# The eighth sequence's work between its two attentions, placed beside the seventh sequence's second attention

### Which function is being tuned?

```python
def _L0_attn_ref(x, w_qkv, w_out, b_out):
    ...
    attn_num = jnp.exp(jnp.einsum('bhqd,bhkd->bhqk', q_rot, k_rot) / scale)
    attn_den = jnp.exp(jnp.einsum('bhqd,bhkd->bhqk', q, k) / scale)
    attn_den = jnp.sum(attn_den, axis=-1, keepdims=True)
    attn = attn_num / attn_den
    causal = jnp.tril(jnp.ones((c, c), jnp.float32))[None, None]
    attn = jnp.where(causal == 0, 0.0, attn)
    y = jnp.einsum('bhqk,bhkd->bhqd', attn, v)
    y = y.transpose(0, 2, 1, 3).reshape(b, c, d)
    return y @ w_out.T + b_out

def _L0_ffn_ref(x, ...):
    ...
    x = x + mla_attention(rmsnorm(x, norm1_w), Wq, Wdkv, Wuk, Wuv, Wo, ln_g, ln_b)
    x = x + moe(rmsnorm(x, norm2_w), gate_w, gate_b, W1, b1, W2, b2)
    return x

x = L0_attn_x                                  # (8, 1024, 256)
x = x + _L0_attn_ref(_layernorm(x, axis=-1), ...)
x = x + _L0_ffn_ref(_layernorm(x, axis=-1), ...)
```

### What was edited?

The loop ends one sequence earlier. A new list for sequence 6 keeps the first attention of 7 as it was and mixes `project_second` of 7, its first group load and the maxima of its first group into the second attention of 6. `finish(6)` goes into the second attention of 7. The tensors that both sequences would use at once are doubled for sequence 7: its residual `xs` and its `zs` lie in two quarters of `plain`, which only the first attention uses, its `xn` (with the latent in it) is `y0`, and its second attention's values are in `vs[0]`, the first attention's. The load of sequence 7's residual waits for the last product of its first attention, and no longer for the rows of the sequence before. The places not shown only call the new helpers (`xs_of`, `zs_of`, `xn_of`, `latn_of`, `latt_of`, `vs_of`) where the tensors stood.

```diff
--- before.py
+++ after.py
@@ -220,12 +220,19 @@
             + second_attention(0, merged(project_first(2), [(3 * NSTEP, ("group", 0, 0, 2))])))
 
 
+def items_of_last():
+
+    groups = [(0, ("group", 0, 1, 1)), (NSTEP, ("group", 0, 2, 1)), (2 * NSTEP, ("group", 0, 3, 1)),
+              (3 * NSTEP, ("group", 1, 0, 0))]
+    beside = merged(project_second(1), [(3 * NSTEP + 1, ("group", 1, 0, 1))], maxima(0, 1, 3 * NSTEP + 5))
+    return (attention(0, 1, merged(finish(-1), project_second(0), groups, maxima(0, 0, 3 * NSTEP + 3)))
+            + second_attention(0, beside))
+
+
 def items_of_end():
 
     alone = lambda part: [x for _, x in part]
-    before, later = parted(project_second(0))
-    return (alone(merged(finish(-1), before)) + [("group", 1, 0, 0)] + alone(merged(later, maxima(0, 0, 2)))
-            + second_attention(0, []) + alone(finish(0)))
+    return second_attention(0, finish(-1)) + alone(finish(0))
 
 
 def items_of_all():
@@ -236,8 +243,8 @@
         return [x for x in items if 0 <= x[-1] < B]
 
     first = items_of_start()
-    items = first + [x for b in range(B - 1) for x in placed(items_of_loop(), b)]
-    return items + placed(items_of_end(), B - 1), len(first)
+    items = first + [x for b in range(B - 2) for x in placed(items_of_loop(), b)]
+    return items + placed(items_of_last(), B - 2) + placed(items_of_end(), B - 1), len(first)
 
 
 class Plan:
@@ -352,6 +359,8 @@
         vs = [sb(f"vs{a}", [P, TT, HEADS, HD + 1]) for a in range(2)]
         plain = sb("plain", [P, 2, 2, GROUP * T], BF16)
         turned = sb("turned", [P, 2, 2, GROUP * T], BF16)
+
+        xs_last, zs_last = (plain[:, i, 1 - i, :].bitcast(F32).rearrange("p (t d) -> p t d", t=TT) for i in range(2))
         x_plain = plain[:, 0, 0, :].bitcast(F32).rearrange("p (t d) -> p t d", t=TT)
         prob = sb("prob", [P, 2, GROUP * HALF])
         o_sb = sb("o_sb", [P, 2, HALF])
@@ -360,8 +369,6 @@
         stats = sb("stats", [P, TT, 6])
         mv = sb("mv", [P, TT, 2])
         t8 = sb("t8", [P, 6, TT])
-        xn_flat = xn[:].rearrange("p t d -> p (t d)")
-        latn, latt = xn_flat[:, 0:T], xn_flat[:, T:2 * T]
         maxes = sb("maxes", [P, GROUP * TT])
         mrow = sb("mrow", [GROUP * TT, 2, P])
         mpart = sb("mpart", [GROUP * TT, PARTS, P], BF16)
@@ -436,6 +443,24 @@
             def starts(item):
                 return plan.at[item] < early
 
+            def xs_of(q):
+                return xs_last if q == B - 1 else xs
+
+            def zs_of(q):
+                return zs_last if q == B - 1 else zs
+
+            def xn_of(q):
+                return y0 if q == B - 1 else xn
+
+            def latn_of(q):
+                return xn_of(q)[:].rearrange("p t d -> p (t d)")[:, 0:T]
+
+            def latt_of(q):
+                return xn_of(q)[:].rearrange("p t d -> p (t d)")[:, T:2 * T]
+
+            def vs_of(a, q):
+                return vs[0 if q == B - 1 else a]
+
             def xin_of(q):
                 return xs if q < 2 else x_plain
 
@@ -492,13 +517,16 @@
                                 filled(sp, turn)
                             sp.dma_start(xin_of(q)[:, :, :], x_of(q)).then_inc(x_landed, 16)
                         elif kind == "residual":
+                            if q == B - 1:
+
+                                sp.wait_ge(pv_done, plan.pv[("pv", 0, NALL - 1, q)] + 1)
                             turn = plan.last_before(lambda k: k[0] == "turn" and k[1] == "xt0" and k[3] < 2, item)
                             filled(sp, turn)
                             prior = plan.last_before(lambda k: k[0] == "rows", item)
-                            if prior:
+                            if prior and q < B - 1:
 
                                 sp.wait_ge(rows_out, 48 * (plan.rows[prior] + 1))
-                            sp.dma_start(xs[:], x_of(q)).then_inc(residual_landed, 16)
+                            sp.dma_start(xs_of(q)[:, :, :], x_of(q)).then_inc(residual_landed, 16)
                         elif kind == "table":
 
                             prior = plan.last_before(lambda k: k[0] == "cosine", item)
@@ -562,11 +590,11 @@
                             rows_q = rows[0:B * T].rearrange("(b t p) c -> b p t c", b=B, p=P)
                             rows_q = rows_q[q]
                             wait_normed(sp, 2, q)
-                            sp.dma_start(rows_q[:, :, 0:D], xn[:]).then_inc(rows_out, 16)
+                            sp.dma_start(rows_q[:, :, 0:D], xn_of(q)[:]).then_inc(rows_out, 16)
                             sp.wait_ge(onehot_ready, plan.pick[("pick", q)] + 1)
                             sp.dma_start(chosen[q],
                                          onehot[:]).then_inc(rows_out, 16)
-                            sp.dma_start(rows_q[:, :, D:2 * D], xs[:]).then_inc(rows_out, 16)
+                            sp.dma_start(rows_q[:, :, D:2 * D], xs_of(q)[:, :, :]).then_inc(rows_out, 16)
 
                     sp.wait_ge(s_const, 16 * (len(consts) + len(late_consts)))
                     for i in range(2):
...
                                 wait_normed(pe, 2, q)
                             else:
-                                last_ot = plan.last_before(lambda k: k[0] == "ot" and k[1] == 1, key)
+                                last_ot = plan.last_before(lambda k: k[0] == "ot" and k[1] == 1 and k[4] == q, key)
                                 pe.wait_ge(t_drained, plan.bank[last_ot] + 1)
-                            src = lambda t: xn[:, t, c * P:(c + 1) * P]
+                            src = lambda t: xn_of(q)[:, t, c * P:(c + 1) * P]
                         slot = take(key)
                         for t in range(TT):
                             last = nc.tensor.transpose(slot[:, t * P:(t + 1) * P], src(t), idf[:])
...
@@ -781,7 +809,7 @@
                             for j in range(GROUP):
                                 last = nc.tensor.matmul(
                                     o_bank[32 * j:32 * j + HD + 1, lo - half * HALF:HALF],
-                                    vs[a][:, kb, GROUP * g + j, :],
+                                    vs_of(a, q)[:, kb, GROUP * g + j, :],
                                     prob[:, plan.pv[item] % 2, j * HALF:j * HALF + w],
                                     start=kb == 0, stop=closes(s), tile_position=(0, 32 * j))
                             last.then_inc(pv_done, 1)
...
```

More of the change, by code:

```diff
@@ L612, in turn @@
                             wait_normed(pe, 3, q)
-                            src = lambda t: latn[:, t * P:(t + 1) * P]
+                            src = lambda t: latn_of(q)[:, t * P:(t + 1) * P]
                         else:
@@ L640, in project @@
                             if a == 1 and tensor == "k":
-                                pairs = [(wuk_sb[:, blk * P:(blk + 1) * P], latt[:, cols])]
+                                pairs = [(wuk_sb[:, blk * P:(blk + 1) * P], latt_of(q)[:, cols])]
                             elif a == 1:
@@ L692, in _ @@
                                 wait_drained(pe, ("turn", "lt", 0, q))
-                                token_rows(item, lambda c, t: latt[:, t * P:(t + 1) * P], [wuv_sb[:]], D)
+                                token_rows(item, lambda c, t: latt_of(q)[:, t * P:(t + 1) * P], [wuv_sb[:]], D)
                         elif kind == "op":
@@ L872, in _ @@
                             pool.wait_ge(residual_landed, 16 * (plan.residual[item] + 1))
-                            nc.gpsimd.tensor_tensor(xs[:], xs[:], bout_sb[:].unsqueeze(1).to_broadcast([P, TT, D]),
+                            nc.gpsimd.tensor_tensor(xs_of(q)[:, :, :], xs_of(q)[:, :, :], bout_sb[:].unsqueeze(1).to_broadcast([P, TT, D]),
                                                     ALU.add).then_inc(bias_added, 1)
@@ L900, in token_stats @@
                             dve.wait_ge(x_landed, 16 * (plan.getx[("getx", q)] + 1))
-                        src = {0: lambda t: xin_of(q)[:, t, :], 1: lambda t: xs[:, t, :], 2: lambda t: zs[:, t, :],
-                               3: lambda t: latn[:, t * P:(t + 1) * P]}[which]
+                        src = {0: lambda t: xin_of(q)[:, t, :], 1: lambda t: xs_of(q)[:, t, :],
+                               2: lambda t: zs_of(q)[:, t, :],
+                               3: lambda t: latn_of(q)[:, t * P:(t + 1) * P]}[which]
                         for t in range(4 * part, 4 * part + 4):
@@ L949, in norm @@
                             for t in tiles:
-                                ins = nc.vector.tensor_scalar(zs[:, t, :], xs[:, t, :], mv[:, t, 0:1],
+                                ins = nc.vector.tensor_scalar(zs_of(q)[:, t, :], xs_of(q)[:, t, :], mv[:, t, 0:1],
                                                               t8[:, 2, t:t + 1], ALU.subtract, ALU.mult)
@@ L957, in norm @@
                             for t in tiles:
-                                ins = nc.vector.tensor_scalar(xn[:, t, :], zs[:, t, :], t8[:, 4, t:t + 1], None, ALU.mult)
```

(18 more changed lines are left out.)

### What does the profiler show before the change?

One profiled execution on the slowest core, in us unless ns is written; L12 is line 12 of the kernel. 1 busy time (PEld: TensorE's weight loads), 2 busy tenths in 40 slices (PEclk: granted clock), 3 DMA queues, 4 the chain that ended last, 5 costly groups with the idle time before them and its releaser, 6 DMA issues. The chain is left out here.

```text
span 4427.3 us, 57113 instructions
## 1 busy us (share of the span) xinstructions
PE 3675.9 (83%) x21642; PEld 1753.0 (40%) x21642; DVE 2153.8 (49%) x3706; ACT 2391.2 (54%) x3642; POOL 376.9 (9%) x276
## 2 busy tenths in 40 slices
PE   4878888888788878887988788879887567599999
PEld 1223333333333334333433343334333323467776
DVE  4431566355635673566446744574455564322222
ACT  1887853875387637763786377636864114011111
POOL 1000000000001000100010000000000000322222
PEclk8999999999999999999999999999999779699999
DMA  5435323532262216222632253224321021311111
GB/s 120 97 76 91 72 49 75 122 70 51 61 136 60 61 51 133 64 65 50 132 64 63 59 123 69 68 59 106 84 51 40 29 58 31 123 49 50 50 48 41
DMA packets 184795, 321.04 MB, mean 73 GB/s; under 512 B 27822, under 2 KB 61871, under 8 KB 183280
## 3 DMA queue, kind: packets, MB, share of 16 engines
q1 hardware_dynamic: 175952, 291.43, 29.7%
q0 software_dynamic: 8576, 25.96, 1.9%
HBM read 215.73 MB, written 101.98 MB: 72 GB/s over the span
## 5 line engine op out<-in xcount | busy, mean ns | idle before, releaser
L842 ACT ACTIVATE prob<-slot 128x1024 f32<-128x1024 f32 (+2 forms) x1280 | 1189.2, 938 | 1226.0 <-PE slot L742 759.4
L853 ACT ACTIVATE slot<-slot 128x1024 f32<-128x1024 f32 x1024 | 1045.6, 1022 | 80.1 <-PE slot L750 80.1
L738 PE MATMUL slot<-turned 99*128 99x512 bf16 (+6 forms) x3072 | 824.4, 343 | 244.8 <-DVE maxes L1092 65.9
L1092 DVE TENSOR_REDUCE maxes<-slot 128x1 f32<-128x768 f32 (+7 forms) x768 | 707.4, 954 | 348.1 <-PE slot L767 344.8
L750 PE MATMUL slot<-plain 96*128 96x512 bf16 x2048 | 619.3, 394 | 127.9 <-ACT slot L853 71.6
L782 PE MATMUL o_bank<-prob,vs 128*17 128x512 f32 (+3 forms) x6144 | 672.0, 512 | 12.9 <-DVE o_sb L1114 6.1
L738 PEld LDWEIGHTS slot<-turned 96*128 96x128 bf16 (+1 forms) x3072 | 279.9, 100 | 696.2 <-issue 163.8
L764 PE MATMUL slot<-turned 96*128 96x512 bf16 (+3 forms) x1536 | 406.7, 344 | 143.5 <-DVE maxes L1092 70.2
L742 PE MATMUL slot<-mask_sb,idb 128*128 128x128 bf16 x2048 | 401.7, 225 | 0.0
L884 POOL TENSOR_TENSOR tmp<-tmp,table_sb 128x1024 f32<-128x1024 f32 x64 | 159.3, 2490 | 2388.9 <-ACT tmp L825 1373.7
L750 PEld LDWEIGHTS slot<-plain 96*128 96x128 bf16 x2048 | 148.0, 99 | 451.8 <-ACT slot L853 191.0
(11 more groups left out here) (143 smaller groups left out, 3432.1 us busy)
## 6 DMA issues: line engine op xcount, KB each, us to landing
head_parts<-parts SPq DMA_DIRECT2D x288, 256.0 KB
turned<-head_parts SPq DMA_DIRECT2D x448, 128.0 KB, 8.0
plain<-head_parts SPq DMA_DIRECT2D x224, 128.0 KB, 6.8
turned<-head_parts SPq DMA_DIRECT2D x64, 384.0 KB, 5.8
turned<-head_parts SPq DMA_DIRECT2D x64, 256.0 KB, 6.2
plain<-head_parts SPq DMA_DIRECT2D x32, 384.0 KB, 4.6
xs<-in_x SPq DMA_DIRECT2D x10, 1024.0 KB, 16.5
plain<-head_parts SPq DMA_DIRECT2D x32, 256.0 KB, 5.3
```

Source lines behind the costliest of these rows:

```text
L738: last = nc.tensor.matmul(dst, head(turned, g % 2, 1, j, rows_)[:, kb * P:(kb + 1) * P], head(turned, g % 2, 0, j, rows_)[:, lo:lo + w], s ...
L842: nc.scalar.activation(dst.rearrange("p (h n) -> p h n", h=heads)[:, :, 0:w], slot[:].rearrange("p (h n) -> p h n", h=heads)[:, :, 0:w], A ...
L853: nc.scalar.activation(slot[:], slot[:], ACT.Exp, scale=SCALE, accum_out=sums[:, qb, h:h + 1]).then_inc(drained(item), 1)
L1092: nc.vector.reduce_max(maxes[:].rearrange("p (j t) -> p j t", t=TT)[:, j:j + heads, qb], slot[:].rearrange("p (h n) -> p h n", h=heads)[:, ...
```

### How fast was the old version?

| what | value |
|---|---|
| median of 3 runs | 4430.63 us (4428.39 to 4440.68) |
| profiled execution, its own time | 4429.14 us |
| profiled execution, span | 4427.3 us |
| mean granted TensorE clock | 0.935 |
| PE busy | 3675.9 us (83% of the span) |
| ACT busy | 2391.2 us (54%) |
| DVE busy | 2153.8 us (49%) |
| POOL busy | 376.9 us (9%) |

### Faster or slower?

The edit saved 1.2% of the run time.

The changed kernel takes 4382.6 us, the kernel before 4435.66 us (medians of 4 runs each). The ratio is 0.9882, with a 95% interval of 0.9861 to 0.9903: faster by 1.2%, about 53 us. The profiled spans are 4378.4 us and 4427.3 us, 48.9 us apart, and the mean granted clock is 0.937 (0.935 before).

The account below looks back on a forecast made before the run. No single engine was full; engines in one ordered list wait for each other's chains. 168 us saved less 66 given back (48, 15 and 3) made 102 us less: 4328 us, range 4304 to 4354.

Parts of the forecast that it names:

- The stretch with no attention: Between the second attentions of the seventh and eighth sequences: 168 us, all on the path that sets the end, saved.
- a wait for the maxima's transfer: Between the second attentions of the seventh and eighth sequences: some 3 us of waiting stays.
- The tail with the experts: At the kernel's end: the experts and the tail stay as they are.
- the growth of the seventh sequence's second attention: Second attention of 6, with project_second and first maxima beside it: from 157 us to 205 us, 48 more.
- 12 for the maxima: Second attention of 6: maxima add about 12 us, from a 43.5 us group with them against about 32.
- 25 taken over from another attention: Second attention of 6: the rest of the new work adds 25 us, as a first projection did beside the attention of 5.
- crowding: Second attention of 6: 11 us on top, as residual statistics share steps with a group's maxima and PE waits for DVE.
- the 48 us of PE's work: Bare stretch: 48 us of PE at the higher clock for project_second and the first maxima.
- The growth of the eighth's second attention: Second attention of 7: finish(6) beside it brings some 25 us of DVE and 15 of PE, and adds 15 us.
- The rival of the prediction: Both attentions grow by the whole 168 us if every DVE chain step stalls PE: 4436 us; no separate chance given.

### Why was the prediction wrong?

The direction was right and the size was not: a gain of 102 us was forecast, to 4328 us in a range of 4304 to 4354, and the change brought about 53 us (4382.6 us; ratio 0.9882, interval 0.9861 to 0.9903).

**What was removed was sized rightly.** The stretch with no attention was said to be 168 us, wholly on the path. PE was busy for 85 us of it, at a clock of 0.70. It is wholly gone: between the second attention of the seventh sequence and that of the eighth only 1.9 us are left, a wait for the maxima's transfer that had been put at 3 us. The tail with the experts stayed as it was, as forecast.

**The step that failed is the growth of the seventh sequence's second attention.** This attention now carries project_second of the eighth sequence, from the first attention's output to the second's inputs. Its growth was put at 48 us and measured 92 (157.4 to 249.1 us). This is the main cause of the measured outcome: of 168 us removed, 92 came back here and 23 in the eighth's second attention. The 48 us were a sum of 12 for the maxima, 25 taken over from another attention that has a first projection beside it, and 11 on top for crowding. None of the three measures what project_second costs. The attention that served as the yardstick for the 25 us had PE busy for 147 us, 21 more than the bare one; project_second and the maxima brought 66 more (start and end, length, then PE, PEld, DVE, ACT and POOL busy, clock, DMA share, GB/s):

```profile
2844.10:3026.20 182.10, 147.07 (x975) 66.41 (x973) 122.19 (x172) 75.58 (x86) 9.97 (x4) 0.93 0.33 74
```

The 12 us were a misreading too. They compared one group of heads with the stretch from the end of the last maxima to the end of the attention, which holds more than a group: 25 instructions of ACT against 22.

```profile
3371.39:3414.90 43.51, 34.23 (x276) 14.46 (x274) 24.36 (x33) 19.43 (x22) 0.00 (x0) 1.00 0.22 38
3414.90:3446.60 31.70, 26.59 (x231) 10.58 (x230) 2.67 (x10) 21.02 (x25) 0.00 (x0) 0.95 0.10 36
```

Scaled to 22 instructions a group without maxima takes 28 us, and the maxima cost about 16, which is an estimate from these rows. The measured 92 us have three parts:

- PE's own added work, about 50 us. PE was busy 126 us before and 192 us after, 66 more. Scaled to the clock of before (192 x 0.88 / 0.96 = 176) it is 50 more. That is an estimate from the two rows, and it is close to the 48 us of PE's work that the prediction itself had estimated from the bare stretch. With finish(6) taken out of that stretch, PE is busy for 63.5 us in it at a clock of 0.72, which scales to the same 48. The sum did not use this figure. Its 48 us of growth are the same number by chance, and they leave nothing for any wait on top of PE's work.
- More idle time of PE, about 26 us, most of it waiting for DVE. The idle time did not fill; it rose from 31 to 57 us, and waits for DVE rose from 15 to 42 us. DVE's own work in the stage more than doubled (74 to 161 us). In the third group of heads it was busy 60 of 85 us, and PE, ACT and DVE all follow one list, so each score tile that shares a slot with a maxima tile or a rotation stands behind it. In the fourth group 7.9 us were a wait for the load of the next sequence's first group, which was issued late behind this chain; waits for the maxima's transfer shrank by 5.7 us in exchange.
- A lower granted clock (a mean over the stretch), about 16 us: 0.88 in place of 0.96, the rest of PE's 66 us. Its cause was not isolated, and its size is loose: the bare attention had 0.91 and PE busy for 133 us in another profile, and against that one the growth is 86 us. With the same matmuls placed eight steps sooner the clock was 0.93, and PE was busy 181 us in place of 192.

The Trainium skill, page "TensorE: Matmul & The Clock Gate", section "A second HAM failure mode: psum-queue depth-cycling", states that short idle times between groups of matmuls, from cycling through PSUM, make the clock swing between its two levels. The traces agree in part: the clock was 0.96 with 31 us of idle time and 0.88 with 57 us, but also 0.91 with 30 us and, with the maxima cut in the kernel before, 0.93 with 21 us.

**The runs bear the DVE part out, and show a second part in the transfers.** With the row maxima reduced over 128 columns only (56 us less for DVE, PE's tiles unchanged), the grown attention took 223 us in place of 249, and PE's waits for DVE fell from 42 to 23 us. The same cut in the kernel before saved 9 us for 41 us of DVE. By PE's idle time a microsecond of DVE cost 0.31 us with the work beside it and 0.24 without, so it is not shown that the added work made DVE's time much dearer. With PE's tiles of the maxima cut to 128 columns and DVE's work unchanged, the attention lost only 8 us, but the clock was 0.82, so that run does not separate PE's work from its clock. Moving the items of project_second eight steps sooner, part of them into the first group where DVE had been busy 27 of 50 us, brought the attention to 228 us with no work taken away. Of these 21 us, 9 were waits for transfers (the load just named was there in time), 5 were waits for DVE, 11 were PE's busy time at a higher clock, and 4 were lost to waits for ACT. The move and the DVE cut together brought the attention to 211 us with PE idle for 33 us, about as in the bare attention. The 54 us of growth left there are almost all PE's busy time, which bears out that PE's added work alone costs about 50 us. How the rest splits is worked out from busy and idle times of single profiles.

**The crowding was named, and mis-sized.** By crowding the prediction meant work that meets in the same steps. It said that the residual's statistics fall into the steps of a group's maxima and that PE then waits for DVE, and gave it 11 us. The added waits for DVE were 27 us. The largest share of the growth in idle time was not at the statistics, in the second group (4 us), but behind them, in the third (10 us) and the fourth (13 us). The fourth group, with the maxima of the next sequence and the values in it, grew by 31 us in all (20.1 to 51.0), where 12 us had been put down; its wait of 7.9 us for a load was not foreseen.

**The growth of the eighth's second attention was too small as well.** It was put at 15 us for finish(6), the work behind the seventh's second attention, and measured 23.4 us (158.7 to 182.1), of which PE's busy time is 21 us (130.0 to 151.2) where 15 had been put down. With that half of the change alone it was 23.3 us (182.0), and the bare stretch was 43 us shorter, not only by the work of finish(6) but because the residual's load no longer waited for its rows. In the kernel before, DVE stood idle for 14.6 us until the residual was there:

```profile
3498.20 2.48 DVE L1057 TENSOR_TENSOR xs<-slot,xs 128x1024 f32<-128x1024 f32 x2 [14.58 <-POOL xs L873]
```

That half alone made the kernel 16 us faster (8 to 24), about a third of the gain.

**The rival of the prediction** was that the attentions grow by the whole 168 us. They grew by 115 us, so two thirds of the way to it.

### What carries over to other kernels?

When work moves beside a stage that is not full, take its own time on the busiest engine as the least that it adds. In this kernel 21, 21 and 66 us more of PE's busy time made three attentions 25, 23 and 92 us longer; idle time made of waits between engines did not take up the work. Look at the second engine and at the transfers group by group, and at when a load that the next group needs can be issued: here moving the same items eight steps sooner gave 21 us back, 9 of them waits for transfers. An attention that carries other work is a yardstick only for the same amount and mix of work: the first projection, which added 25 us, brought a third of the PE time and gives eight of its copies to ACT, where project_second gives all of its copies to DVE.

### What did the hardware show that was not expected?

Less work for PE stood beside a lower granted clock: with PE's tiles of the maxima cut to 128 columns, PE was busy for 73% of the grown attention in place of 77%, the clock of the stretch was 0.82 in place of 0.88, and only 8 of its 249 us were saved. It is one profile of each. The Trainium skill, page "TensorE: Matmul & The Clock Gate", section "What's actually happening", says that the throttled state is the default and that activity releases it, and these two rows agree with it. The bare attention does not follow it: with DVE's part of the maxima cut, PE's busy share rose from 80 to 86% and the clock was 0.93 in place of 0.96.

The same attention with nothing but one GpSimd operation beside it was granted 0.96 in one profile and 0.91 in another, and took 157 and 163 us. The eighth's second attention, with finish(6) beside it, took 182 to 188 us in the profiles of five kernels that have the same work there (counted from DVE's last reciprocal before it). A term of 5 us in one profile is therefore not to be read as a cause.
